# Two middle cross-attention stages: softmax division after the value matmul, once per group

**Profile.** How to read it: one execution, slowest core, us unless ns; L and a number is a source line. 1 busy time by engine, 2 the same in 40 slices (tenths; PEclk the granted TensorE clock), 3 DMA queues, 4 the chain that set the end, 5 groups by cost and what they waited for, 6 DMA issues and landing times.

```text
span 1238.6 us, 23474 instructions
## 1 busy us (share of the span) xinstructions
PE 872.9 (70%) x8115; PEld 701.1 (57%) x8118; DVE 749.3 (60%) x1865; ACT 490.1 (40%) x1201; POOL 315.6 (25%) x402
## 2 busy tenths in 40 slices
PE   1336345059995683999976589975999999738981
PEld 1225132046774682666654589963677777638871
DVE  5866878963665335786665645646766566473334
ACT  1441428123774352365452433322343433215550
POOL 1000000001440572443320077730000000007771
PEclk9658677576997795897686889996899999858996
DMA  8200000006001118000001011126000000011113
GB/s 205 78 1 1 1 0 1 0 1 153 1 1 34 37 53 239 10 1 0 0 1 35 1 49 49 47 66 180 1 2 0 0 0 0 1 34 50 52 52 116
DMA packets 72966, 48.06 MB, mean 39 GB/s; under 512 B 19546, under 2 KB 65636, under 8 KB 72900
## 3 DMA queue, kind: packets, MB, share of 16 engines
q1 hardware_dynamic: 64484, 31.80, 9.6%
q0 software_dynamic: 6464, 13.25, 3.7%
q10 hardware_dynamic: 1952, 2.15, 0.6%
HBM read 33.74 MB, written 13.43 MB: 38 GB/s over the span
## 4 chain that ended last, share of the span: by engine, by line
PE 51%; DVE 27%; ACT 5%; POOL 5%; issue 5%; DMA 4%; DVEq 0%; ACTq 0%; POOLq 0%; SPq 0%; another core or an unknown queue 0%
PE ps L2062 8%; PE ps L2076 4%; PE ps L1604 4%; PE ps L1862 4%; PE ps L1924 3%; PE ps L1616 3%; PE ps L1818 3%; POOL rows_y L550 3%; POOL arena L545 2%; PE ps L1828 2%; PE ps L1882 2%; PE ps L1907 2%; DMA rows_y<-arena,row_out 2%; PE ps L1846 2%; PE ps L1871 2%
## 5 line engine op out<-in xcount | busy, mean ns | idle before, releaser
L545 POOL DMA_INDIRECT arena<-rows_x,row_in x101 | 99.9, 989 | 226.2 <-DVEq L1216 196.3
L2062 PE MATMUL ps<-arena 128*128 128x128 f32 x1120 | 147.5, 282 | 0.8 <-ACT arena L1542 0.3
L2062 PEld LDWEIGHTS ps<-arena 128*128 128x128 f32 x1120 | 137.3, 197 | 2.2 <-issue 1.1
L2076 PE MATMUL ps<-arena 128*128 x808 | 110.1, 279 | 8.2 <-DVE arena L1179 6.9
L550 POOL DMA_INDIRECT rows_y<-arena,row_out x101 | 104.6, 1036 | 41.7 <-issue 22.0
L1604 PE MATMUL ps<-q,onesb 128*128 128x256 bf16 x482 | 78.9, 311 | 48.5 <-DVEq L860 48.5
L2076 PEld LDWEIGHTS ps<-arena 128*128 128x128 f32 x808 | 98.4, 192 | 13.5 <-issue 13.3
L1165 DVE COPY arena<-arena 128x644 f32 (+1 forms) x101 | 61.8, 612 | 72.0 <-DVE arena L1179 30.5
L1616 PE MATMUL ps<-ident,xh 128*128 128x128 f32 x128 | 36.9, 440 | 87.0 <-DVE xh L606 71.0
L883 DVE TENSOR_REDUCE arena<-ps 128x8 f32<-128x512 f32 (+1 forms) x96 | 57.1, 595 | 61.0 <-PE ps L1862 55.4
L1604 PEld LDWEIGHTS ps<-q,onesb 128*128 128x128 bf16 x482 | 48.0, 109 | 78.5 <-DVEq L860 49.5
(11 more groups left out here) (295 smaller groups left out, 1842.5 us busy)
## 6 DMA issues: line engine op xcount, KB each, us to landing
arena<-rows_y SPq DMA_DIRECT2D x20, 256.0 KB, 4.5
arena<-in_L_ffn_w SPq DMA_DIRECT2D x2, 2048.0 KB, 9.2
arena<-in_L_ffn_w SPq DMA_DIRECT2D x16, 256.0 KB, 6.6
rows_x<-xh SPq DMA_DIRECT2D x3, 1024.0 KB, 5.8
rows_x<-zero SPq DMA_DIRECT2D x1, 2560.0 KB, 10.3
arena<-in_L_ffn_gate_proj SPq DMA_DIRECT2D x8, 256.0 KB, 5.2
arena<-in_L_ffn_up_proj SPq DMA_DIRECT2D x8, 256.0 KB, 5.3
arena<-in_L_ffn_down_proj SPq DMA_DIRECT2D x1, 2048.0 KB, 10.1
```

The lines of the kernel that those rows point to most:

```text
L545: g.indirect_dma_start(xq[:, q % XS, :], None, rows_x, bass.IndirectOffsetOnAxis(row_in[:, q:q + 1], 0)).then_inc(sem(f"xq_loaded{q % XS}" ...
L2062: ins = pe.matmul(ps[:, 2 * m + s_ % 2, P * f:P * f + P], wst[:, s_ % 4, lo:lo + P], xqT[:, s_ % 2, :], start=True, stop=True)
L2076: ins = pe.matmul(ps[:, 4 + s_ % 2, 0:P], hT[:, s_ % 2, f, :], w2[:, P * f:P * f + P], start=(f == 0), stop=(f == NF - 1))
```

**Timings so far.**

| What | Value |
|---|---|
| Median of 3 runs | 1233.61 us (1223.0 to 1236.45) |
| Profiled execution: its time / its span | 1240.35 us / 1238.6 us |
| Busy, whole span: PE / DVE / ACT / POOL | 872.9 / 749.3 / 490.1 / 315.6 us |
| Chain that ended last, by engine | PE 51%, DVE 27%, ACT 5%, POOL 5%, issue 5%, DMA 4% |
| Granted TensorE clock, mean of the span | 0.819 |

**Reference program.**

```python
x = x + tanh(g_xattn[l]) * xattn(layernorm(x), ctx)       # l = 0..3, each followed by a gated ffn

# layer 1                                                  # layer 2: also biases on q, k, v and the output, and
attn = einsum('bqhd,bkhd->bhqk', Q, K) * scale             #   attn = clip(attn, -10000, 10000) ahead of softmax
attn = softmax(attn, axis=-1)
out  = einsum('bhqk,bkhd->bqhd', attn, V).reshape(B, Lq, 128)
return out @ W_O
```

**Modification.** In the two stages the exponentials go to the transpose as they are; GpSimd's two passes (`total`, `weigh`) and VectorE's `inverse` go. V is stored with a column of ones behind each head's values, in blocks of 2 x (d+1) columns for the two batch items that share the partitions, and the value matmul is turned round: the transposed exponentials are stationary and V moves, so that each head's row sums come out beside its values, by tokens. One `divide` per group (a reciprocal and a broadcast multiply on VectorE) writes the weighted values; two transposes on TensorE and one copy on ScalarE bring them to features for the projection, in place of the sixteen small copies. In layer 2 the cap of the shifted scores at zero moves from VectorE, ahead of the exponential, to GpSimd, as a minimum with one behind it. The output of the projection moves from PSUM bank 7 to bank 5, and several waits change with it. The pipeline's fill and drain are adapted in the same manner and not shown.

```diff
@@ -406,10 +406,9 @@
-                n, dh = NSUB[l], P // HEADS[l]
-                d["v"] = view(o, 8 * n * (64 + dh)).rearrange("p (b n) -> p b n", b=8)
-                d["v_own"] = d["v"].rearrange("p b (j x) -> p b j x", j=n)
-                d["v_all"] = view(o, 8 * n * (64 + dh))
+                heads, dh = HEADS[l], P // HEADS[l]
+                d["v"] = view(o, 4 * heads * (dh + 1)).rearrange("p (b c e) -> p b c e", b=2 * heads, c=2)
+                d["v_all"] = view(o, 4 * heads * (dh + 1))
             o += 2304
...
@@ -486,43 +488,35 @@
                 g.partition_all_reduce(amaxg[:, :], amaxp[:, :], P, RED.max).then_inc(sem("amaxg_ready"), 1)
-            def weigh_groups(l, src):
+            def stage_groups(l, src):
                 t = att(l)
-                n = 4 if l == 1 else 8
-                w = n * S
-                g.memset(t["v_all"], 0.0).then_inc(sem("v_cleared"), 1)
+                dh = P // HEADS[l]
+                own(g.memset(t["v_all"], 0.0))
+                own.wait()
+                for c in range(2):
+                    own(g.memset(t["v"][64 * c:64 * c + 64, :, c, dh:dh + 1], 1.0))
+                own.wait()
+                g.sem_inc(sem("v_cleared"), 1)
                 def stage_context(i):
                     g.wait_ge(sem(f"v_mm_{l}"), i + 1)
                     cols = src[:, i * GT:i * GT + GT] if isinstance(i, int) else src[:, bass.ds(i * GT, GT)]
                     g.tensor_copy(ctxs[:, :], cols).then_inc(sem("ctx_staged"), 1)
-                def total(i, u):
+                def cap(i, u):
                     g.wait_ge(sem("s_exp"), UNITS * i + (UB[l] + u + 1))
-                    p_ = t["p"][:, u, 0:w].rearrange("p (n s) -> p n s", s=S)
-                    h_ = t["half"][:, u, 0:n, :]
-                    g.tensor_tensor(h_, p_[:, :, 0:S // 2], p_[:, :, S // 2:S], ALU.add).then_inc(sem("half_ready"), 1)
-                def weigh(i, u):
-                    g.wait_ge(sem("rec_ready"), UNITS * i + (UB[l] + u + 1))
-                    p_ = t["p"][:, u, 0:w].rearrange("p (n s) -> p n s", s=S)
-                    rec = t["rec"][:, u, 0:n].unsqueeze(2).to_broadcast([P, n, S])
-                    g.tensor_tensor(p_, p_, rec, ALU.mult).then_inc(sem("prob"), 1)
-                def group(i, first=False):
-                    if not first:
-                        weigh(i - 1, 3)
-                    total(i, 0)
-                    for u in range(1, UNITS):
-                        weigh(i, u - 1)
-                        total(i, u)
-                        if u == 1:
-                            stage_context(i)
-                group(0, first=True)
+                    g.sem_inc(sem("cap_waited"), 1)
+                    g.tensor_scalar(t["p"][:, u, :], t["p"][:, u, :], 1.0, None, ALU.min).then_inc(sem("prob"), 1)
+                def group(i):
+                    stage_context(i)
+                    if l == 2:
+                        for u in range(UNITS):
+                            cap(i, u)
+                group(0)
                 with g.Fori(1, NG) as i:
                     group(i)
-                weigh(NG - 1, 3)
             for l in (1, 2, 3):
                 if last < 2 * l + 1:
...
@@ -869,10 +863,13 @@
                 sub = 4 if l != 1 else 2
                 w = S * sub * 2
                 n_k = 4 if l == 3 else NSUB[l]
-                steps = {"vec_own": UNITS * (2 if l == 1 else 4 if l == 2 else 3) + 2, f"k_ready_{l}": n_k, f"s_sub_{l}": UNITS,
-                         f"x_added_{l}": 1}
+                heads, dh = HEADS[l], P // HEADS[l]
+                n_v = {1: UNITS + 3, 2: 2 * UNITS + 3, 3: 3 * UNITS + 2}[l]
+                steps = {"vec_own": n_v, f"k_ready_{l}": n_k, f"s_sub_{l}": UNITS, f"x_added_{l}": 1}
                 if l == 3:
                     steps["o_half_3"] = 4
+                else:
+                    steps[f"o_ready_{l}"] = 1
                 def scores(i, u):
@@ -886,19 +883,19 @@
                     if l == 2:
                         own(v.tensor_scalar(t["max"][:, u, 0:n], t["max"][:, u, 0:n], CLAMP, -CLAMP, ALU.min, ALU.max))
                         own.wait()
-                        own(v.scalar_tensor_tensor(p_, s_, -CLAMP, top, ALU.max, ALU.subtract))
-                        own.wait()
-                        own(v.tensor_scalar(p_, p_, 0.0, None, ALU.min), f"s_sub_{l}")
+                        own(v.scalar_tensor_tensor(p_, s_, -CLAMP, top, ALU.max, ALU.subtract), f"s_sub_{l}")
                         return
                     own(v.tensor_tensor(p_, s_, top, ALU.subtract), f"s_sub_{l}")
-                def inverse(i, u):
-                    n = 2 * sub
-                    v.wait_ge(sem("half_ready"), UNITS * i + (UB[l] + u + 1))
-                    own(v.tensor_reduce(t["sum"][:, u, 0:n], t["half"][:, u, 0:n, :], AX.X, ALU.add))
-                    own.wait()
-                    v.reciprocal(t["rec"][:, u, 0:n], t["sum"][:, u, 0:n]).then_inc(sem("rec_ready"), 1)
+                def divide(i):
+                    v.wait_ge(sem(f"av_mm_{l}"), i + 1)
+                    av = ps[:, 4, 0:2 * heads * (dh + 1)].rearrange("p (h c e) -> p h c e", c=2, e=dh + 1)
+                    rec = t["rec_heads"][:, 0:2 * heads].rearrange("p (h c) -> p h c", c=2)
+                    own(v.reciprocal(rec, av[:, :, :, dh]))
+                    own.wait()
+                    own(v.tensor_tensor(t["o"].rearrange("p (c h d) -> p h c d", c=2, d=dh), av[:, :, :, 0:dh],
+                                        rec.unsqueeze(3).to_broadcast([P, heads, 2, dh]), ALU.mult), f"o_ready_{l}")
                 def weigh(i, u):
...
@@ -945,7 +942,8 @@
                 def add_group(i):
                     v.wait_ge(sem("att_mm"), i + (GB[l] + 1))
                     xg = x[:, 2 * i:2 * i + 2, :] if isinstance(i, int) else x[:, bass.ds(2 * i, 2), :]
-                    own(v.scalar_tensor_tensor(xg, ps[:, 6 if l == 3 else 7, 0:GT].rearrange("p (j d) -> p j d", d=D), gates[:, l:l + 1],
+                    at = ps[:, 6, 0:GT] if l == 3 else ps[:, 5, GT:2 * GT]
+                    own(v.scalar_tensor_tensor(xg, at.rearrange("p (j d) -> p j d", d=D), gates[:, l:l + 1],
                                                xg, ALU.mult, ALU.add), f"x_added_{l}")
...
@@ -967,22 +965,19 @@
                     if l != 3:
                         older = not isinstance(i, int) or i > 1
                         scores(i, 0)
-                        if not first:
-                            inverse(i - 1, 3)
                         scores(i, 1)
-                        inverse(i, 0)
                         if first and l == 2:
                             add_offset()
+                        scores(i, 2)
                         if older:
                             add_group(i - 2)
-                        scores(i, 2)
-                        inverse(i, 1)
-                        if older:
-                            group_statistics(i - 2)
                         scores(i, 3)
                         if more:
                             keys(i + 1)
-                        inverse(i, 2)
+                        if older:
+                            group_statistics(i - 2)
+                        if not first:
+                            divide(i - 1)
                         return
                     else:
                         weigh(i, 1)
...
@@ -1446,8 +1441,7 @@
                     dh = P // HEADS[l]
                     for c in range(2):
                         r = slice(64 * c, 64 * c + 64)
-                        ins = s.copy(t["v_own"][r, :, :, 32 * c:32 * c + dh],
-                                     ps[r, 7, 0:GT].rearrange("p (b j d) -> p b j d", b=8, d=dh))
+                        ins = s.copy(t["v"][r, :, c, 0:dh], ps[r, 7, 0:GT].rearrange("p (b d) -> p b d", d=dh))
                     ins.then_inc(sem(f"v_ready_{l}"), 1)
...
@@ -1459,14 +1453,11 @@
                                ps[:, 4, :].rearrange("p (k h s) -> p k h s", k=4, h=2)[:, :, hh, :]
                                ).then_inc(sem(f"o_other_{l}"), 1)
-                def narrow(i, u):
-                    if l == 3:
-                        return
-                    s.wait_ge(sem(f"av_mm_{l}"), UNITS * i + (u + 1))
-                    for b in range(4):
-                        ins = s.copy(t["o"][32 * u:32 * u + 32, S * b:S * b + S], ps[32 * b:32 * b + 32, 4 + u % 2, 0:S])
-                    ins.then_inc(sem(f"o_other_{l}"), 1)
+                def output_T(i):
+                    s.wait_ge(sem(f"o_T_mm_{l}"), i + 1)
+                    s.copy(t["o_T"].rearrange("p (h c s) -> p c h s", h=2, c=2),
+                           ps[:, 5, 0:GT].rearrange("p (c h s) -> p c h s", c=2, h=2)).then_inc(sem(f"o_T_ready_{l}"), 1)
                 def group(i, more, first=False):
                     if l == 3:
...
@@ -1488,19 +1479,17 @@
                     for u in range(3):
                         if not first:
```

(77 more changed lines are left out.)

**After the run.** Faster: a run takes 2.7% less time than it did.

The kernel takes 1199.33 us (median of 10 runs, 1192.7 to 1207.41) where the kernel before takes 1233.82 (10 runs, 1223.0 to 1240.14): a ratio of 0.9728, 95% interval 0.969 to 0.9766. The profiled execution took 1203.03 us with a span of 1201.3 us, against 1240.35 and 1238.6. On the chip of the first four experiments, three of the thirteen runs of the kernel before were slow (over 1.5% above its fastest), and all times here leave them out.

A forecast was written before the change was run, and what follows sets the result against it. TensorE was taken to bound layer 1, TensorE and VectorE closely together layer 2. Savings of 21 us in layer 2 and 4 us in layer 1 led to a forecast of 1208 us, range 1191 to 1226.

The forecast's parts named there:

- VectorE's load reaches the end through that wait and through the clock that falls behind it: Layer 2: TensorE waits for VectorE's masked keys, 6.8 us in 110, and the clock falls to 0.75.
- The groups of 14 and 17 us: Layer 2 before: a 14 us group has TensorE busy 13.94, VectorE 12.40; later groups take 17 us at clock 0.75.
- About 9 us remain: Layer 2: VectorE's 12.4 us per group loses cap, sum and reciprocal, some 4 us, and it no longer limits.
- the division at 0.7 us: Layer 2: the one new division per group on VectorE was estimated at 0.7 us.
- 1.6 us less: Layer 2, TensorE: a group's value matmuls, 3.2 us, shrink by 1.6 us with 18 columns moving in place of 64.
- 12.7: Layer 2: TensorE's need per group after the change, about 12.7 us without the wait, two transposes costing 0.36 us.
- 13.94 us: Layer 2 before: TensorE's busy time in a group of 14 us.
- 3 us for each of seven groups: 21 us: Layer 2: TensorE's 12.7 us per group against an average of about 16 saves 3 us in each of seven groups.
- 4 us over the stage: Layer 1: only the 0.4 us that TensorE idles per group can be gained, 4 us over the stage.
- The drain gains nothing: Drain: no gain, since division, transpose and copy replace weighing and narrowing.
- The way to the other side: Both stages: VectorE's late division and the ScalarE round trip stall TensorE, clock falls, about 1250 us; slower by over 1% 0.05.

The follow-up runs named there:

- the first four experiments: Kernel before: layer 2 normalisation left out, 1219.87 us; more filler, 1227.58 us. Kernel after: VectorE's old layer 2 work put back, 1241.69 us; cap alone back, 1209.44 us.

**Why the prediction was right, and where its sum was off.**

Forecast were 1208 us (1191 to 1226), 26 us less; measured were 1199.33, 34.5 less. The direction, the mechanism and the range held.

**The main cause, shown.** Of the 37.3 us between the two profiled spans, 25.9 lie in the seven intervals of layer 2's steady part (from the matmuls that make one group's V, its value rows, to the next group's), which fell from 115.2 to 89.3 us. Before, VectorE had 13.1 to 13.4 us of work in a steady group, as read in the run with more filler, and TensorE needed 13.1 at the upper clock. The masked keys that VectorE makes for the next group came late, TensorE paused for 1 to 2 us, and behind three of four such pauses the clock fell to its lower level, so that two intervals took 22.6 and 24.5 us in place of 13. The change took the sums, reciprocals and cap from VectorE (9.4 us left), the pauses went, and the clock stayed up. Three runs show it from both sides. With those passes put back on VectorE (the sums over data that nobody uses) and all else of the change kept, the stage took 160.9 us, as before (160.2; after 128.0). With the old value matmul and the old copies, but the normalisation left out, the seven intervals took 90.0 us, 13.1 for a steady group. And with 128 more filler matmuls in the old stage the intervals became shorter, 101.3 us, since TensorE no longer paused; the kernel took 1227.6 us against 1239.4 on that chip.

VectorE need not be the slower engine for this. Its busy time per interval, as a mean over the seven, was 12.4 us before and 12.5 with all passes put back, where TensorE's intervals average 12.8 at the upper clock; with the sums alone put back (11.1) one interval fell to the lower clock, with the cap alone (10.2) none. No run moved the work within VectorE's program at the same load, so amount and place are not told apart.

**"VectorE's load reaches the end through that wait and through the clock that falls behind it."** Right, and the clock was the larger part: 6.8 us of waits, and an estimated 19 us of slow work behind them (25.9 less 6.8). The groups of 14 and 17 us that the forecast named were windows of these lengths, not groups: the groups under them took 12.5 and 14.1, and 22.6 and 13.1 us.

**"About 9 us remain" on VectorE, the division at 0.7 us.** Right: 9.4 and 0.77 us.

**"1.6 us less" for the value matmuls of a group,** by turning them round so that 18 columns move in place of 64. This step failed. Start to start, the value matmuls of a unit (a quarter of a group) take 0.61 us before and 0.58 after at the upper clock, 0.12 us for a group. The moving side went from 64 columns to 18, but the stationary side is 64 wide in both, and its loading takes 0.55 us of a unit, before and after (value matmuls and weight loads of one unit, before and then after):

```profile
592.99 0.69 PE L1893 MATMUL ps<-arena 128*64 128x64 f32 x16
...
592.99 0.55 PEld L1893 LDWEIGHTS ps<-arena 128*64 128x64 f32 x16 [0.17 <-issue]
```

```profile
544.02 0.65 PE L1892 MATMUL ps<-arena 128*64 128x18 f32 x16
544.60 1.08 PE L1854 MATMUL ps<-arena 32*64 32x256 f32 x8
...
544.02 0.55 PEld L1892 LDWEIGHTS ps<-arena 128*64 128x64 f32 x16
```

So TensorE needs 13.0 us per group and not 12.7. That the two lie so close is luck: the sum also began too high, from 13.94 us, where a group without a pause took TensorE 13.1 before already, and the two errors nearly cancel. TensorE's own work per group hardly changed.

**"3 us for each of seven groups: 21 us" in layer 2.** Mis-sized: 25.9. The groups of before averaged 16.5 us (115.2 / 7), not 16, and those of after 12.8 (89.3 / 7), for the first and the last of the intervals hold less work (12.2 and 12.1 us).

**"4 us over the stage" in layer 1.** Right for what it named: the intervals between groups and the drain behind the last gave 3.6 us. The stage gave 10.4, since its fill (what lies ahead of the first group's value rows) went from 31.9 to 25.2 us with the same program on TensorE, the clock rising to its upper level at about 288 us in place of 302. That was in no term of the sum.

**The fills.** Missed, in both stages: -6.7 and -4.0 us. The one difference found in them is GpSimd's clearing of V, 128 x 2304 before and 128 x 576 after in layer 2. Before, it runs into VectorE's normalisation, and TensorE, which transposes the tiles, waits 1.56 us:

```profile
484.79 5.78 DVE L606 TENSOR_SCALAR xh<-x,mv,rstd 128x128 f32<-128x128 f32 x16
485.19 1.50 PE L1616 MATMUL ps<-ident,xh 128*128 128x128 f32 x5 [17.88 <-DVE xh L606]
486.09 2.02 POOL L493 MEMSET arena<- 128x2304 f32 x1 [16.00 <-DVEq L1240]
488.25 2.84 PE L1616 MATMUL ps<-ident,xh 128*128 128x128 f32 x11 [1.56 <-DVE xh L606]
```

```profile
473.90 4.33 DVE L600 TENSOR_SCALAR xh<-x,mv,rstd 128x128 f32<-128x128 f32 x16
474.30 4.46 PE L1607 MATMUL ps<-ident,xh 128*128 128x128 f32 x16 [18.03 <-DVE xh L600]
475.21 0.58 POOL L494 MEMSET arena<- 128x576 f32 x1 [16.04 <-DVEq L1235]
```

(The lines are of layer 2, before and then after; in layer 1 the wait was 0.71 us before and none after.) In layer 2 all five traces with the short clearing fill in 28.2 to 28.5 us, and all three with the long one in 32.2 to 34.0. The 1.5 us of the collision are seen; that the rest comes from the clock's rising earlier behind it fits the traces, but no run changed the clearing alone, so it stays open. In layer 1, where the fill took 25.1 to 25.2 us in four traces with the short clearing, a fifth with it filled in 31.4 us all the same, so part of that gain may be chance.

**"The drain gains nothing."** Off by 0.8 and 2.3 us. In layer 2 most of it is the clock (0.87 before, 0.96 after): in the run with more filler the old drain took 10.9 us at a clock of 1.00, against 12.8 before and 10.5 after.

**The way to the other side**, the new round trip stalling TensorE, did not come: the transposes of the weighted values waited for nothing in the seven intervals of layer 2, and 1.2 us in its drain. It was real all the same: with VectorE's old passes put back, TensorE paused there for 0.7 to 0.8 us in three intervals, and twice the clock fell. The rest of the kernel gave 5.3 us back; 2.7 of it lie in the feed-forward of layer 2, from its second layer norm on, which took 180.3 to 181.1 us in all five traces with the turned value matmul and 178.0 to 178.8 in the three with the old one. Why was not followed up.

**The total.** The terms gave 25 us, the two stages 42.6, and the rest of the kernel took 5.3 of it back. The mechanism in layer 2's groups was forecast; that the total came within 9 us of the forecast, with 10.7 us of fills in no term and 5.3 lost elsewhere, is in part luck.

**What to carry to other kernels.**

Where an engine's wait drops TensorE's clock, the wait's own length (here 6.8 us) is not the price: compare the same group at either clock (13 against 22 to 25 us), and ask how much slack the feeding engine has against TensorE at the upper clock (with 12.4 us against 12.8 the stage stalled, with 10.2 it did not). A few filler matmuls at the wait tell, in one cheap run, whether the clock is part of a loss: if the stage gets shorter with more work in it (115.2 to 101.3 us here), it is. And turning a matmul round to move fewer columns saves little where loading the stationary side is what takes the time.

**What the runs showed of the hardware.**

- A pause's length alone did not tell whether the clock fell: before, a pause of 1.09 us left it at 1.00, one of 1.84 us was followed by 3.4 us at the lower level, and pauses of 1.82 and 2.02 us by 17 and 20 us; with VectorE's old passes put back, a pause of 0.81 us was followed by 17 us, and one of 0.69 us by none.
- GpSimd's minimum with a constant over 128 x 512 floats took 1.485 us, longer than its own multiply by a broadcast operand over that shape (1.11 us on average, in the stage before), and 3.4 times VectorE's 0.43 us.
- While GpSimd cleared 128 x 2304 floats in 2.02 us, one of VectorE's sixteen normalising operations took 2122 ns (median 342); with 128 x 576 the longest took 678. The page "SBUF — State Buffer" of the Trainium skill (section "Who interferes with whom") has it that a VectorE operation of this kind can run in a mode in which it and a GpSimd one block each other for a whole instruction over ports that they share; the trace agrees in the time, and that the ports are the reason no run shows.
- The same TensorE program in layer 1's fill ran at a mean clock of 0.53 or 0.68 and took 31 to 32 or 25 us.
